# W1's score columns: from TensorE transposes and products to GpSimd products and VectorE sums, in a two-layer graph-attention kernel on eight cores

## The chip, the cores and the metric

One Trainium2 chip, all eight of its cores. Each core works on two of the sixteen graphs by itself; nothing is exchanged between cores. The metric is the device time in microseconds of the slowest core for one execution. The engines are TensorE (PE; its weight loads are listed as PEld), VectorE (DVE), ScalarE (ACT), GpSimd (POOL) and SyncE (SP), which here only issues DMAs.

## The reference

x is 16 graphs x 1024 nodes x 512 features, adj is 16 x 1024 x 1024 and sparse. There are two layers; each ends in a residual sum and a layer norm. Cut to what matters:

```python
# layer 0 (8 heads of 64)
Wh_r = leaky_relu((h @ W_r).reshape(B, H, N, d), 0.2)
e    = Wh_l @ a + swapaxes(Wh_r @ a, 2, 3)     # the row term drops out of the softmax
att  = softmax(where(adj > 0, e, NEG))
x    = layernorm(x + elu(att @ Wh_r))
# layer 1 (8 heads of 64)
h    = einsum('bnf,hfo->bhno', x, W)
s1   = einsum('bhno,ho->bhn', h, a1)
s2   = einsum('bhno,ho->bhn', h, a2)
e    = leaky_relu(s1[..., :, None] + s2[..., None, :], 0.2)
x    = layernorm(x + softmax(where(adj > 0, e, NEG)) @ h)
```

s1 and s2 are linear in x: s1 = x @ (W[h] @ a1[h]). So W @ a1 and W @ a2, 16 columns in all (8 heads, two vectors), can be worked out once from the weights and set beside W as columns of the projection. These are "W1's score columns". The change is about how they are computed.

## The kernel before

A core takes its two graphs (batches b = 0 and 1) as 8 tiles of 128 rows each. All the work of an engine stands in a list written out by hand, `ORDER`: one string for each engine, with names of stages and counts. Each engine runs its list strictly in order, and waits on semaphores between them. The items of each stage come from `streams()`.

Layer 0, for the 16 tiles n: SP loads a tile of x transposed (`load_xt`, ring of 4). ACT makes its high part `xT_hi` (`split_x`, L680), DVE the low part `xT_lo` (L879), and PE projects it by W_r with three products for each of 4 chunks (`first0` for tiles 0 and 1, `project0` L1163 to L1165 for the others). ACT applies the leaky ReLU (`leaky`, L689). POOL multiplies by the vector a (`leaky`, L563, into `rows_in`) and DVE sums over 64 (`score`, L892). The adjacency comes as int32 in 16 loads of 512 KB on ACT's queue (`load_adj`, L669), in a ring of two buffers: load m waits until mask m-2 is made. DVE makes each mask (`mask`, L885). When the 8 scores of a batch are there, the largest is found over tiles and partitions (`top0`, L920; `turn_top0`, `spread_top0`, PE and DVE), subtracted (L924), and ACT takes the exponential (`spread_top0`, L712). Then `weigh0` weights each head: POOL L571, ACT L719, DVE L930. PE sums over neighbours (`sum0`, L1215): 32 sums s of 16 matmuls each, 8 for each half of the heads of each batch. s = 0 needs 4 weighted heads and 8 masks, s = 16 needs 12 and 16. DVE divides each (`divide0`, L940 and L942) into `x_res` or `hp1`. PE runs at most three sums ahead of the divisions. ELU (ACT L730, L732, DVE L961), residual (POOL L584), statistics (DVE L968, L970; POOL L595, L597; DVE L976) and the norm (ACT L737) follow.

Layer 1 projects x again (`project1`, L1239 to L1247), now with W1 and its score columns. After that the long part of the kernel runs: `all1` (L1288) and `sums1` (L1312) on PE, and `gates` on DVE (L1039), 256 instructions that build gated adjacency tiles.

The part that changes is W1's preparation. SP loads W in 4 DMAs of 256 KB into `w1_raw` (rows 0 to 3 of `x_res`), and, once W_r is split, a1 and a2 as two rows of 2 KB into `a12` (row 8 of `x_res`). ACT and DVE split W1 into its high and low parts (`split_w1`, L694, L896). PE transposes W1 in four groups of 4 (`turn_w1`, L1179) through `ps_y`, ACT copies them to `w1_t` (rows 4 to 7 of `x_res`, L702). PE turns a12 (`turn_a`, L1171), DVE lays it out by heads (L901), and PE multiplies (`weigh_w1`, L1187, 16 products) into `ps_wa`. ACT and DVE split these 64 numbers a partition (`low_w1`, L706, L906), and `w1_ready` then reaches 2. The first `sum0`, the first `divide0` (it writes over W1's rows) and `load_rows` (x for the residual, in rows 8 to 11) wait for that.

Of the kernel before, what the change touches and what calls it, by code (L numbers as in the profile page):

```python
# [1349 lines left out]
```

## Time and profile before

| | us |
|---|---|
| three runs | 386.4, 386.74, 387.8 |
| median | 386.74 |
| span of the profiled execution on its slowest core (core 4) | 386.1 |
| spans of the eight cores in it | 382.3 to 386.1 |
| PE busy, of the span | 370.2 (96%) |
| DVE busy | 305.6 (79%) |
| POOL busy | 263.3 (68%) |
| ACT busy | 260.5 (67%) |
| PE clock granted, mean of the core | 0.992 |

The span is that from the core's first to its last instruction. The median of the runs is 0.6 us above the profiled span; no other time of the profiled execution is given. "Busy" counts only work; an engine that stands in a semaphore wait is idle. A row of the timeline gives the start, the length, the engine, the line and the operation, and in square brackets the idle time just before it with what ended it. Rows with "x2" and more are runs of instructions merged into one.

### The profile page before, as it was taken

The numbers are of one execution on the slowest core, as the hardware profiler recorded it, in microseconds if no ns is written. First come the engines' busy times: TensorE is split into PE (matmuls) and PEld (weight loads), VectorE is DVE, ScalarE is ACT, GpSimd is POOL, SyncE is SP. The second block draws the span as 40 slices with busy tenths as digits, with TensorE's granted clock in tenths as the row PEclk, the third lists the DMA queues.
The fourth block names the chain that finished last, engine by engine and source line by source line (L and its number), as shares of the span: only waits on it lengthen the run. The fifth ranks groups of instructions, "written<-read, shape, count | busy, mean of one in ns | idle before, by whom it ended". The sixth has DMA issues, their size and how long they took to land.

```text
span 386.1 us, 7919 instructions; the slowest of 8 cores (382.3 to 386.1 us)
## 1 busy us (share of the span) xinstructions
PE 370.2 (96%) x2827; PEld 356.4 (92%) x2827; DVE 305.6 (79%) x580; ACT 260.5 (67%) x737; POOL 263.3 (68%) x270
## 2 busy tenths in 40 slices
PE   8899999999999999999999999999999999999980
PEld 6688789999999998999999999999999999999980
DVE  2567688888868662338799889999999999998984
ACT  4455254065572764675667789699998888978994
POOL 2425377377826265533359799998998999988672
PEclk9999999999999999999999999999999999999996
DMA  7889757613468616321000000000000410000005
GB/s 191 222 190 248 223 146 203 180 40 109 110 201 235 220 55 180 96 67 43 2 2 2 3 0 3 0 2 3 1 2 29 145 48 27 31 29 19 11 29 190
DMA packets 19899, 34.11 MB, mean 88 GB/s; under 512 B 6034, under 2 KB 6034, under 8 KB 19860
## 3 DMA queue, kind: packets, MB, share of 16 engines
q1 hardware_dynamic: 17556, 25.21, 23.0%
q10 hardware_dynamic: 2304, 8.39, 7.5%
q8 instruction: 23, 0.38, 0.4%
q14 instruction: 16, 0.13, 0.1%
HBM read 25.20 MB, written 8.39 MB: 87 GB/s over the span
## 4 chain that ended last, share of the span: by engine, by line
PE 78%; DVE 12%; DMA 6%; issue 2%; ACT 1%; POOL 0%; ACTq 0%; DVEq 0%; POOLq 0%
PE ps_four L1312 14%; PE ps_pair L1288 13%; PE ps_y L1312 13%; PE ps_y L1215 8%; DVE gate L1039 6%; DMA hh<-adjT 5%; PE ps_pair L1215 4%; PE ps_four L1163 2%; PE ps_four L1165 2%; PE ps_four L1164 2%; PE ps_y L1239 2%; PE ps_y L1247 2%; PE ps_y L1246 2%; PE ps_y L1245 2%; PE ps_y L1241 2%; PE ps_y L1240 2%
## 5 line engine op out<-in xcount | busy, mean ns | idle before, releaser
L1039 DVE SCALAR_TENSOR_TENSOR gate<-ps_four,fac,at 128x512 fp32r<-128x512 f32 x256 | 172.0, 741 | 8.7 <-PE ps_y L1312 7.9
L1288 PE MATMUL ps_pair<-xs,at 128*128 128x260 f32 x512 | 72.4, 283 | 0.0
L1312 PE MATMUL ps_four<-xs,gate 128*128 128x260 f32 x512 | 68.4, 283 | 0.3 <-DVE gate L1039 0.3
L1312 PE MATMUL ps_y<-xs,gate 128*128 128x260 f32 x496 | 67.3, 282 | 0.0
L1288 PEld LDWEIGHTS ps_pair<-xs,at 128*128 128x128 f32 x512 | 66.8, 188 | 0.4
L1312 PEld LDWEIGHTS ps_four<-xs,gate 128*128 128x128 f32 x512 | 64.5, 188 | 0.7 <-DVE gate L1039 0.5
L1312 PEld LDWEIGHTS ps_y<-xs,gate 128*128 128x128 f32 x496 | 63.7, 188 | 0.5
L824 ACT ACTIVATE ax<-ps_pair,fac 128x130 f32<-128x130 f32 x128 | 40.4, 374 | 15.9 <-PE ps_pair L1288 15.7
L625 POOL TENSOR_TENSOR xs<-xw,xs 128x1040 fp32r<-128x1040 f32 x16 | 35.9, 2243 | 19.8 <-ACT xs L809 19.8
L642 POOL TENSOR_TENSOR ev<-ev,ax 128x520 f32<-128x520 f32 (+1 forms) x32 | 37.9, 1184 | 7.2 <-ACT ax L824 3.1
L639 POOL TENSOR_TENSOR ev<-ev 128x520 f32<-128x520 f32 (+1 forms) x32 | 35.0, 1095 | 2.7 <-ACT ev L845 2.6
L861 ACT ACTIVATE ev<-ev,rden 128x64 f32<-128x64 f32 x124 | 33.1, 357 | 2.6 <-DVE rden L1082 2.5
L571 POOL TENSOR_TENSOR xw<-wh,frp 128x520 f32<-128x520 f32 x16 | 19.6, 1239 | 20.4 <-ACT frp L712 13.5
L584 POOL TENSOR_TENSOR x_res<-x_res,rows_in 128x512 f32<-128x512 f32 x16 | 21.4, 1353 | 17.3 <-DMA x_res<-x 15.8
L737 ACT ACTIVATE x_res<-x_res,nbias,rstd 128x512 f32<-128x512 f32 x31 | 23.7, 809 | 12.5 <-DVE nbias L976 12.4
L563 POOL TENSOR_TENSOR rows_in<-wh,a_bc 128x512 f32<-128x512 f32 x16 | 20.5, 1298 | 16.6 <-ACT wh L689 8.9
L656 POOL TENSOR_TENSOR x_res<-x_res,ev 128x256 f32<-128x256 f32 (+1 forms) x32 | 23.1, 728 | 8.0 <-ACT ev L861 8.0
L842 ACT ACTIVATE ev<-ps_four,fac 128x130 f32<-128x130 f32 x64 | 22.0, 376 | 7.8 <-PE ps_four L1312 5.3
L680 ACT ACTIVATE xT_hi<-hh 128x512 fp32r<-128x512 f32 x16 | 10.1, 629 | 23.7 <-PE ps_four L1165 8.0
L619 POOL TENSOR_TENSOR xw<-hh,p 128x780 f32<-128x780 f32 x16 | 24.4, 1525 | 0.6
L879 DVE TENSOR_TENSOR xT_lo<-hh,xT_hi 128x512 fp32r<-128x512 f32 x16 | 14.4, 903 | 12.3 <-ACT xT_hi L680 12.2
L1163 PE MATMUL ps_four<-w,xT_hi 128*128 128x512 f32 x56 | 22.7, 406 | 1.0 <-DVE xT_lo L879 1.0
(168 smaller groups left out, 828.0 us busy)
## 6 DMA issues: line engine op xcount, KB each, us to landing
hh<-adjT ACTq DMA_DIRECT2D x16, 512.0 KB, 5.2
x_res<-x_scratch SPq DMA_DIRECT2D x24, 256.0 KB, 4.2
hh<-xT SPq DMA_DIRECT2D x16, 256.0 KB, 5.8
x_res<-x SPq DMA_DIRECT2D x16, 256.0 KB, 4.8
x_scratch<-x_res SPq DMA_DIRECT2D x16, 256.0 KB, 2.4
out<-x_res SPq DMA_DIRECT2D x16, 256.0 KB, 2.1
x_res<-W_r SPq DMA_DIRECT2D x4, 256.0 KB, 6.1
x_res<-W SPq DMA_DIRECT2D x4, 256.0 KB, 8.3
```

The lines of the kernel that those rows point to most:

```text
L619: pool.tensor_tensor(xw[:, 0:S, :, :], hh[b][:, 0:S, h, :].unsqueeze(2).broadcast_to([P, S, 2, C]), p12[b][:, 0:S, :, h].unsqueeze(3).broa ...
L625: pool.tensor_tensor(xs[:, n % Q, :, 1:4:2, :], xw[:, :, :, :], xs[:, n % Q, :, 0:4:2, :].bitcast(F32), ALU.subtract).then_inc(xs_ready, 1)
L639: pool.tensor_tensor(e[:, :, 0:2, :], e[:, :, 0:2, :], e[:, :, 2:4, :], ALU.add).then_inc(ev2_ready, 1)
L642: pool.tensor_tensor(e[:, :, 0:2, :], e[:, :, 0:2, :], ax[n // 2 % 2][:, 0:tiles(m), head, :, :], ALU.add).then_inc(ax_added, 1)
L737: act.activation(r, r, ACT.Identity, scale=rstd[i][:, c:c + 1], bias=nbias[i][:, c:c + 1]).then_inc(normed, 1)
L824: ins = act.activation(ax[j % 2][:, i, e, :, :], ps_ax[:, e * 2 * C:(e + 1) * 2 * C].rearrange("p (a c) -> p a c", a=2), ACT.Copy, scale=f ...
L861: ins = act.activation(e[:, i, 3, 0:d], e[:, i, 2, 0:d], ACT.Copy, scale=rden[m % EV][:, i:i + 1])
L1039: ins = dve.scalar_tensor_tensor(out=gate[m % 2][:, u, :], in0=ps_b[m % 2], scalar=fac[b][:, 0, u, h:h + 1], in1=at32[:, u, half * NH:(hal ...
L1163: pe.matmul(y, hi[:, k, :], w0_hi[:, k, :], start=(k == 0), stop=False)
L1215: mm = pe.matmul(ps_sum[s % 3][:, 0:Q * C], at0[b][:, j, c * P:(c + 1) * P], xs0[:, j, part, g * Q:(g + 1) * Q, :], start=(j == 0 and part ...
L1288: mm = pe.matmul(ps_ax[:, 0:4 * C], at32[:, u, c * P:(c + 1) * P], xs[:, s:s + 2, u, 2:4, :].rearrange("p s a c -> p s (a c)"), start=(u = ...
L1312: mm = pe.matmul(gated_sum(M)[:, 0:4 * C], gate[m % 2][:, u, i * P:(i + 1) * P], xs[:, (b * H + h) % Q, u, :, :].rearrange("p a c -> p (a ...
```

## The change

W1's score columns leave PE. `turn_w1`, `turn_a`, PE's `weigh_w1`, ACT's copies to `w1_t`, and POOL's head mask `hsel` go. In their place a1 and a2 are loaded as 128 equal rows each (two DMAs of 256 KB, in rows 4 and 5 of `x_res`, with no wait ahead of them), POOL multiplies one chunk of W1 by one vector (8 products of 128x512, into rows 6 and 7 in turn), and DVE sums each over 64 into 8 numbers a partition (8 reductions, `sum_w1`). The copies and differences that follow (`low_w1`) stay, but read SBUF in place of PSUM.

```diff
-        w1_t = x_res[:, KC:2 * KC, :]
-        a12 = x_res[0:2, T, :]
+        a12 = [x_res[:, KC + i, :] for i in range(2)]
+        w1_a = [x_res[:, KC + 2 + i, :] for i in range(2)]
...
-                sp.wait_ge(w0_ready, KC)
                 for i, vec in enumerate((a1, a2)):
-                    sp.dma_start(a12[i:i + 1, :], vec.rearrange("h (o z) -> z (h o)", z=1)).then_inc(a12_loaded, 16)
+                    sp.dma_start(a12[i], vec.rearrange("h (o z) -> z (h o)", z=1).broadcast_to([P, H * d])).then_inc(a12_loaded, 16)
...
                 if m == 0:
-                    sp.wait_ge(w1_ready, 2)
                     sp.wait_ge(pick_ready, 1)
...
+            def weigh_w1(v, k):
+                n = v * KC + k
+                pool.wait_ge(w1_loaded, 16 * KC)
+                pool.wait_ge(a12_loaded, 32)
+                if n - 1 > 0:
+                    pool.wait_ge(wa_done, n - 1)
+                pool.tensor_tensor(w1_a[n % 2], w1_raw[:, k, :], a12[v], ALU.mult).then_inc(w1_a_ready, 1)
...
+            def sum_w1(v, k):
+                n = v * KC + k
+                dve.wait_ge(w1_a_ready, n + 1)
+                dve.tensor_reduce(wa[:, k, v, :], w1_a[n % 2].rearrange("p (h o) -> p h o", h=H), AX.X, ALU.add).then_inc(wa_done, 1)
...
-            def turn_a(_, __):
-            def turn_w1(_, q):
-            def weigh_w1(_, k):
...
                 s = (2 * b + g) * T + c
-                if s == 0:
-                    pe.wait_ge(w1_ready, 2)
```

The first `divide0` keeps its wait for `w1_ready`. The lists of all five engines are written anew, from the first stage to the last. A line of the list of VectorE shows the kind of edit:

```diff
-        "load_w0 split_x*2 load_w0*3 split_x*4 score*2 split_w1 split_x mask split_x mask score*2 split_x mask split_x "
+        "load_w0 split_x*2 load_w0*3 split_x*4 score*4 split_x*2 split_w1 sum_w1 mask*2 split_x sum_w1*2 split_x score*2 "
```

**GpSimd, from the first score product to the first eight weighted heads.** `rows_in<-wh,a_bc` are the score products of layer 0, `xw<-wh,frp` the weighted heads. Before:

```order
L563 TENSOR_TENSOR rows_in<-wh,a_bc 128x512 x8
L571 TENSOR_TENSOR xw<-wh,frp 128x520 x4
L563 TENSOR_TENSOR rows_in<-wh,a_bc 128x512 x2
L571 TENSOR_TENSOR xw<-wh,frp 128x520 x3
L563 TENSOR_TENSOR rows_in<-wh,a_bc 128x512
L571 TENSOR_TENSOR xw<-wh,frp 128x520
```

After (the new products are L549, `x_res<-x_res`):

```order
L540 TENSOR_TENSOR rows_in<-wh,a_bc 128x512 x5
L549 TENSOR_TENSOR x_res<-x_res 128x512 x3
L540 TENSOR_TENSOR rows_in<-wh,a_bc 128x512
L549 TENSOR_TENSOR x_res<-x_res 128x512 x2
L540 TENSOR_TENSOR rows_in<-wh,a_bc 128x512 x2
L549 TENSOR_TENSOR x_res<-x_res 128x512 x3
L556 TENSOR_TENSOR xw<-wh,frp 128x520 x4
L540 TENSOR_TENSOR rows_in<-wh,a_bc 128x512 x3
L556 TENSOR_TENSOR xw<-wh,frp 128x520 x4
```

Five of the eight new products stand ahead of batch 0's last score product, and all eight ahead of its first weighted head.

**VectorE, up to the largest score of batch 1 (`top_in`) and its subtraction (`frp<-frp,ps_pair`).** `at32b<-hh` are masks of batch 1. Before, with the last of the masks ahead of `top_in`:

```order
L885 TENSOR_SCALAR at32b<-hh 128x1024
L940 RECIPROCAL rden_1<-ps_y 128x4
L942 TENSOR_TENSOR x_res<-ps_y,rden_1 128x4x64
L892 TENSOR_REDUCE frp<-rows_in 128x8
L885 TENSOR_SCALAR at32b<-hh 128x1024
L892 TENSOR_REDUCE frp<-rows_in 128x8
L920 TENSOR_REDUCE top_in<-frp 128x8
```

After:

```order
L866 TENSOR_SCALAR at32b<-hh 128x1024
L873 TENSOR_REDUCE frp<-rows_in 128x8
L920 RECIPROCAL rden_1<-ps_y 128x4
L922 TENSOR_TENSOR x_res<-ps_y,rden_1 128x4x64
L873 TENSOR_REDUCE frp<-rows_in 128x8
L900 TENSOR_REDUCE top_in<-frp 128x8
L866 TENSOR_SCALAR at32b<-hh 128x1024
L892 TENSOR_REDUCE top_one<-ps_pair 8x1
```

Counted from the start, 14 masks stand ahead of batch 1's `top_in` before and 12 after. Two more (the 13th and the 14th) now stand between it and the subtraction.

**ScalarE, from the split of the score columns (`w<-...` of 16 columns) to the exponential of batch 1 (`frp<-frp`).** `hh<-adjT` are the adjacency loads, `wh<-ps_four` the leaky ReLU. Before:

```order
L706 ACTIVATE w<-ps_pair 128x4x16
L719 ACTIVATE xs_sum<-xw 128x8x65
L689 ACTIVATE wh<-ps_four 128x8x64 x2
L669 DMA hh<-adjT 128x1024 x2
...
L689 ACTIVATE wh<-ps_four 128x8x64 x3
L669 DMA hh<-adjT 128x1024 x4
L719 ACTIVATE xs_sum<-xw 128x8x65
L712 ACTIVATE frp<-frp 128x64
```

After:

```order
L700 ACTIVATE xs_sum<-xw 128x8x65 x3
L665 ACTIVATE xT_hi<-hh 128x512
L700 ACTIVATE xs_sum<-xw 128x8x65
L687 ACTIVATE w<-wa 128x4x16
L674 ACTIVATE wh<-ps_four 128x8x64 x3
L654 DMA hh<-adjT 128x1024 x3
L674 ACTIVATE wh<-ps_four 128x8x64
L654 DMA hh<-adjT 128x1024 x3
L693 ACTIVATE frp<-frp 128x64
```

The split of the score columns moved behind all eight weighted heads of batch 0 and the last `split_x`, and the last six adjacency loads stand behind it.

## Rows read from the trace of the kernel before

**Rows 1.** Busy time in five stretches: engine busy (instructions), clock, DMA share, GB/s.
```profile
20.00:58.62 38.62, 37.74 (x191) 31.30 (x190) 28.09 (x40) 17.97 (x31) 17.86 (x15) 1.00 0.75 204
58.62:93.60 34.98, 34.45 (x272) 33.54 (x271) 30.82 (x71) 14.69 (x26) 23.29 (x22) 1.00 0.41 120
93.60:160.00 66.40, 65.94 (x544) 65.04 (x543) 41.45 (x106) 38.26 (x85) 35.40 (x41) 1.00 0.57 165
160.00:386.00 226.00, 214.91 (x1754) 213.15 (x1753) 197.43 (x356) 181.04 (x584) 179.25 (x176) 0.99 0.10 31
```

**Rows 2.** Waits of PE from 55 us on: for whom, us, times, longest.
```profile
PE ps_pair L1197 <- DVE top_in L920: 0.5, 1, 0.5
PE ps_four L1312 <- DVE gate L1039: 0.3, 1, 0.3
PE ps_y L1239 <- DVE xT_lo L987: 0.2, 1, 0.2
```

**Rows 3.** Chain that ended last, 23 to 50 us, in time: start, us, what.
```profile
23.60 0.87 PE ps_y L1179 x8
...
28.14 0.34 PE ps_pair L1171 x4
...
48.62 0.80 PE ps_pair L1187 x8
49.42 0.33 PE ps_four L1163
49.75 0.23 PE ps_four L1164
```

**Rows 4.** Groups by form, GpSimd, 0 to 60 us: busy, mean ns, idle before.
```profile
L563 POOL TENSOR_TENSOR rows_in<-wh,a_bc 128x512 f32<-128x512 f32 x10 | 13.0, 1315 | 15.3 <-ACT wh L689 8.9 <-DVE frp L892 6.3
```

**Rows 5.** Timeline of VectorE and GpSimd, 35 to 57 us.
```profile
35.63 0.69 DVE L885 TENSOR_SCALAR at<-hh 128x1024 fp32r<-128x1024 int32 x1
...
37.06 2.80 POOL L563 TENSOR_TENSOR rows_in<-wh,a_bc 128x512 f32<-128x512 f32 x2 [3.85 <-DVE frp L892]
...
38.86 1.54 DVE L885 TENSOR_SCALAR at<-hh 128x1024 fp32r<-128x1024 int32 x1
40.33 1.27 DVE L892 TENSOR_REDUCE frp<-rows_in 128x8 f32<-128x512 f32 x2
...
46.56 2.17 POOL L571 TENSOR_TENSOR xw<-wh,frp 128x520 f32<-128x520 f32 x2 [6.70 <-ACT frp L712]
...
52.83 2.79 POOL L563 TENSOR_TENSOR rows_in<-wh,a_bc 128x512 f32<-128x512 f32 x2
...
54.49 0.67 DVE L892 TENSOR_REDUCE frp<-rows_in 128x8 f32<-128x512 f32 x1
...
56.71 3.01 DVE L885 TENSOR_SCALAR at32b<-hh 128x1024 fp32r<-128x1024 int32 x2
```

**Rows 6.** Timeline, 58 to 96 us: PE's first sums, and the chain to its 17th.
```profile
58.62 4.04 PE L1215 MATMUL ps_y<-xs_sum,at 128*128 128x260 f32 x32
...
72.35 0.69 DVE L885 TENSOR_SCALAR at32b<-hh 128x1024 fp32r<-128x1024 int32 x1 [1.54 <-DMA hh<-adjT]
...
74.10 0.68 DVE L885 TENSOR_SCALAR at32b<-hh 128x1024 fp32r<-128x1024 int32 x1
...
78.61 0.26 ACT L712 ACTIVATE frp<-frp 128x64 f32<-128x64 f32 x1 [2.76 <-DVE frp L924]
...
78.94 2.52 POOL L571 TENSOR_TENSOR xw<-wh,frp 128x520 f32<-128x520 f32 x2 [6.77 <-ACT frp L712]
...
92.04 1.30 DVE L930 TENSOR_TENSOR xs_sum<-xw,xs_sum 128x520 fp32r<-128x520 f32 x2
...
93.60 2.10 PE L1215 MATMUL ps_y<-xs_sum,at32b 128*128 128x260 f32 x16
95.54 2.10 PE L1215 MATMUL ps_pair<-xs_sum,at32b 128*128 128x260 f32 x16
```

**Rows 7.** The line of the adjacency loads, L669: from issue to landing.
```profile
DMA to landing us min/median/max: 3.5/5.2/7.9
```

More of the change, by code:

```diff
@@ L21 @@
     "tensor": (
[15 rows of a table removed]
-    "scalar": (
-        "load_w0 split_x*2 load_w0*3 split_x leaky load_adj split_x pick split_x load_adj leaky split_x leaky split_w1 "
-        "turn_w1*2 split_x*2 load_adj leaky*2 load_adj leaky*2 split_x*2 load_adj turn_w1*2 split_x leaky load_adj*2 "
-        "split_x load_adj split_x spread_top0 load_adj weigh0 leaky split_x leaky weigh0*2 split_x low_w1 weigh0 leaky*2 "
[19 rows of a table removed]
-    "vector": (
-        "load_w0 split_x*2 load_w0*3 split_x*4 score*2 split_w1 split_x mask split_x mask score*2 split_x mask split_x "
-        "mask score turn_a score split_x mask score*2 top0 mask split_x turn_top0 split_x spread_top0 mask weigh0 mask "
[13 rows of a table removed]
-    "gpsimd": (
[9 rows of a table removed]
[13 rows of a table added]
+    "scalar": (
+        "load_w0 split_x*2 load_w0*3 split_x*3 leaky*3 load_adj*2 split_x split_w1 leaky*2 split_x*3 leaky*2 load_adj*2 "
+        "leaky split_x*2 load_adj*2 split_x*2 spread_top0 load_adj leaky load_adj weigh0*2 split_x leaky pick weigh0 "
[17 rows of a table added]
+    "vector": (
+        "load_w0 split_x*2 load_w0*3 split_x*4 score*4 split_x*2 split_w1 sum_w1 mask*2 split_x sum_w1*2 split_x score*2 "
+        "sum_w1*2 mask*2 split_x score sum_w1 score top0 split_x turn_top0 spread_top0 mask*2 split_x weigh0*2 split_x "
+        "mask split_x score weigh0*2 mask score*2 weigh0*2 sum_w1*2 low_w1 divide0 mask split_x divide0*2 mask score "
[12 rows of a table added]
+    "gpsimd": (
[8 rows of a table added]
     "sync": (
-        "load_w0 load_xt*2 load_w0*3 load_xt*4 load_w1 load_xt*10 load_rows*4 store_x1*4 load_rows*4 store_x1*4 "
-        "load_rows*4 load_x1*8 store_x1*4 load_rows*4 store_x1*4 load_x1*8 load_residual*4 store1*2 load_residual*2 "
-        "store1*2 load_residual*2 store1*12 "),
+        "load_w0 load_xt*2 load_w0*3 load_xt*4 load_w1 load_xt*10 load_rows*4 store_x1*3 load_rows store_x1 load_rows*3 "
+        "store_x1*4 load_rows*4 load_x1*6 store_x1*3 load_rows*2 store_x1 load_rows*2 load_x1*2 store_x1*4 load_x1*8 "
+        "load_residual*4 store1*4 load_residual*4 store1*12 "),
 }
@@ L125, in streams @@
         "pick": [(0, 0)],
-        "turn_w1": [(0, k) for k in range(KC)],
         "spread_top0": batches,
@@ L139, in streams @@
         "score": tiles,
-        "turn_a": [(0, 0)],
         "mask": tiles,
@@ L162, in streams @@
         "project0": [(0, 2), (0, 3), (0, 4), (0, 5), (0, 6), (0, 7), (1, 0), (1, 1), (1, 2), (1, 3), (1, 4), (1, 5), (1, 6), (1, 7)],
-        "weigh_w1": [(0, k) for k in range(KC)],
+        "weigh_w1": [(v, k) for v in range(2) for k in range(KC)],
+        "sum_w1": [(v, k) for v in range(2) for k in range(KC)],
         "sum0": [(b, (g, t)) for b in range(B) for g in range(2) for t in range(T)],
@@ L290, in program @@
         emin = [ps_four[:, i, :] for i in range(3)]
-        ps_w = [ps_y[:, i, :] for i in range(2)]
-        ps_a = ps_ax[:, 0:2 * KC].rearrange("p (k v) -> p k v", k=KC)
-        ps_wa = ps_ax[:, 2 * KC:2 * KC + 2 * KC * H].rearrange("p (k c) -> p k c", k=KC)
+        wa_cols = wa[:, :, :, :].rearrange("p k v h -> p k (v h)")
         ps_turn = [ps_xt, ps_four[:, 3, :].rearrange("p (k n) -> p k n", k=KC)]
@@ L539, in _ @@
             pool.memset(top_diag[:, :], 0.0).then_inc(const_ready, 1)
-            pool.memset(hsel[:, :, :], 1.0).then_inc(hsel_ready, 1)
-            for i in range(2):
-                pool.wait_ge(hsel_ready, i + 1)
-                s = 1 - 2 * i
-                pool.affine_select(out=hsel[:, :, :], in_=hsel[:, :, :], compare_op=ALU.is_ge, fill=0.0, base=(d - 1) * i,
-                                   pattern=[[s * P, KC], [-s * d, H]], channel_multiplier=s).then_inc(hsel_ready, 1)
             pool.wait_ge(w0_ready, KC)
@@ L1113, in stats1 @@
                 statistics((B + b) * T + t, x_res[:, slot(b, t), :])
-            run("vector", {"load_w0": load_w0, "split_x": split_x, "mask": mask, "score": score, "split_w1": split_w1, "turn_a": turn_a, "low_w1": low_w1, "top0": top0,
+            run("vector", {"load_w0": load_w0, "split_x": split_x, "mask": mask, "score": score, "split_w1": split_w1, "sum_w1": sum_w1, "low_w1": low_w1, "top0": top0,
                  "turn_top0": lambda b, _: turn_top(b), "turn_top1": lambda b, _: turn_top(B + b), "spread_top0": spread_top0,
@@ L1166, in project0 @@
                 mm.then_inc(projected, 1)
-            def turn_a(_, __):
-                pe.wait_ge(a12_loaded, 32)
-                for q in range(KC):
-                    mm = pe.transpose(ps_a[:, q, :], a12[:, q * P:(q + 1) * P], ident[0:2, 0:2])
-                mm.then_inc(a12_turned, 1)
-            def turn_w1(_, q):
-                pe.wait_ge(w1_loaded, 16 * KC)
-                if q >= 2:
-                    pe.wait_ge(w1_t_ready, q - 1)
-                for k in range(KC):
-                    mm = pe.transpose(ps_w[q % 2][:, k * P:(k + 1) * P], w1_raw[:, k, q * P:(q + 1) * P], ident[:, :])
-                mm.then_inc(w1_turned, 1)
-            def weigh_w1(_, k):
-                if k == 0:
-                    pe.wait_ge(w1_t_ready, KC)
-                    pe.wait_ge(a_cols_ready, 1)
-                for q in range(KC):
-                    mm = pe.matmul(ps_wa[:, k, :], w1_t[:, q, k * P:(k + 1) * P], a_cols[:, q, :, :].rearrange("p v h -> p (v h)"),
-                                   start=(q == 0), stop=(q == KC - 1))
-                mm.then_inc(wa_done, 1)
             def turn_top(n):
```

27 lines of the change are left out of this document (8 added, 19 removed), and 106 rows, old and new, of the table ORDER.

## The prediction

> **What bounds the kernel now.** I read the busy time by stretches first. From 20 us to the end of the projections at 58.62 us PE is busy 37.74 of 38.62 us, from there to 93.6 us 34.45 of 34.98, and to 160 us 65.94 of 66.40 [rows 1]. VectorE is second: 28.09, 30.82 and 41.45 us in the same stretches. The list of PE's waits says the same: after 55 us it waits three times, 1.0 us in all [rows 2]. So the time is PE's work, and PE's list is not held up. A microsecond taken from PE early is a microsecond at the end, as long as no other engine is then late. The chain of waits shows which work goes: W1's transposes and products lie on it [rows 3].
>
> **What PE loses.** Two pieces of 8 transposes at 0.87 us, the turn of a1 and a2 at 0.34 us, four pieces of products at 0.80 us [rows 3]: 2 x 0.87 + 0.34 + 4 x 0.80 = 5.3 us. The first projection matmul behind such a piece takes 0.33 in place of 0.23 us (the rows at 49.42 and 49.75 [rows 3]), with about six such places 0.6 us. Together **5.9 us**, all ahead of the second sum of layer 0. This is the most that the change can give.
>
> **What GpSimd gains in work.** Eight products of 128x512. The score product of the same size takes 1.32 us in the mean [rows 4], so 8 x 1.32 = 10.5 us. GpSimd sat idle 15.3 us ahead of these score products [rows 4] and 6.70 us ahead of the first weighted head [rows 5], so it has room. But five new products stand ahead of the last score product, 5 x 1.32 = 6.6 us. It ended at 37.06 + 2.80 = 39.9 us after 3.85 us of idle [rows 5], so it comes some 2 to 3 us later or, with waits on VectorE, at the old time. The exponential and the first weighted head come when they did: 45 to 46 us, against 46.56 [rows 5].
>
> **What VectorE gains.** Eight reductions of the same form as the scores', which take 1.27 / 2 = 0.63 us in a row [rows 5], so 5.1 us, less 0.2 for the layout of a1 and a2. VectorE has 28.1 us of work in the 38.6 us ahead of the first sum [rows 1]. Two masks of 3.0 us together at 56.71 [rows 5] belong to batch 1 and now stand behind that sum. That leaves 28.1 - 3.0 + 4.9 = 30.0 us of work. If PE's whole 5.9 us were realised only 38.6 - 5.9 = 32.7 us would be there for it, 92% full, on an engine that waits for loads, for ScalarE and for GpSimd in between.
>
> Such work is also lengthened by GpSimd. A mask takes 0.69 us at 35.63 but 1.54 us at 38.86, while GpSimd works from 37.06 to 39.86 [rows 5]: 0.85 us more. A reduction at 54.49 takes 0.67 us under GpSimd's work of 52.83 to 55.62 [rows 5], as always. So the new reductions are safe and the masks and low parts are not. Each of the new products can lengthen one of them, from 0 to 8 x 0.85 = 6.8 us. I take three, 2.6 us, since four of the eight masks and about six low parts stand among the products and many fall in between. (The Trainium skill, "SBUF — State Buffer", section "SBUF: two separate sides", says that the two engines share a port pair as an exclusive lock, held for a whole instruction, against VectorE operations with two SBUF inputs or in a two-port mode. By that rule, which speaks against moving work to GpSimd here, each collision would cost up to a whole product and the sum could be nearer the upper end; the trace agrees in kind, with 0.85 us.)
>
> So VectorE needs 30.0 + 2.6 = 32.6 us, and of its 10.5 us of waits (38.6 - 28.1) I keep 3.0, for the masks' loads and the first half of the chain of the largest score. The first sum then starts at 20 + 32.6 + 3.0 = **55.6 us, 3.0 us earlier** than at 58.62. Bounds: 5.9 us earlier with nothing in the way, 1.2 us later with all eight collisions (4.2 more).
>
> **What now follows the first sum.** PE no longer waits for `w1_ready`, but the first division does, and PE runs three sums ahead. A sum takes 1.94 us (93.60 to 95.54 [rows 6]), so the fourth wants its division by 55.6 + 5.8 = 61.4 us. The split of the score columns on ScalarE stands behind all eight weighted heads and the last tile. GpSimd brings those from 45.5 us on: eight at 1.1 to 1.3 us and three score products, with three waits for VectorE of about half a microsecond, until 59 us. Then come ScalarE and VectorE: about 60.3 us, the division by 61. That fits without a stall, with 0.5 us to spare.
>
> **The chain that decides, as I read it,** is that of batch 1's largest score. Before, the 13th mask waited 1.54 us for its load until 72.35, the 14th stood at 74.10, the exponential at 78.61, and GpSimd started at 78.94. The 12th weighted head was ready at 92.04 + 1.30 = 93.34, and PE's 17th sum started at 93.60 [rows 6]. From GpSimd's start to that sum are 14.7 us, in which GpSimd has four weighted heads, four residual sums and two roots nearly end to end. The order after has the same pieces there. So the 17th sum can't start sooner than GpSimd's start + 14.7, and the gain of the kernel is at most what that start gains.
>
> The start hangs on the 14th mask, which now stands just ahead of the subtraction, with the last load's issue ahead of the exponential. Loads go two deep, so mask 10 -> load 12 -> mask 12 -> load 14 -> mask 14. Mask 10 stands behind the split of the score columns and three divisions: 60.3 us + 3 x 0.6 + a mask and a low part (1.3 to 2.2, say 1.9) + itself (0.7 to 1.5, say 1.2) = 65.2 us. Each step is a landing and a mask. Landings take 3.5 to 7.9 us, 5.2 in the median [rows 7]; I take 4.6, under the median, since the eight loads of x for the residual and of x transposed are over by then. So 65.2 + 2 x (4.6 + 0.7) = 75.8 us, with 0.9 us for the subtraction and the exponential **76.7 us, against 78.94: 2.2 us earlier**. With 5.2 us each the gain is 1.0, with 3.5 it is PE's own 3.0 or more.
>
> **Later work.** From 93.6 us PE is busy 99% until 160 us, and then 214.91 of 226 us with VectorE at 197.43 [rows 1]. Nothing there waits for a clock time, so a shift is carried through. The new lists reorder layer 1 but neither add nor take work. In the new list of PE the broadcast of a unit's scores (`spread`) stands at the last possible place, just ahead of a unit's first sum, in 13 of 32 units, against 8 before; each may cost VectorE about a quarter of a microsecond of a slack that is some 13%. Bounds from -1 to +1 us; I take 0, the value of a list that is held up for 0.3 us in all by gates [rows 2].
>
> **Sum.** Span 386.1 - 2.2 = 383.9 us. The median of the runs is 0.6 us above the profiled span, so **384.5 us**.
>
> **Rivals.**
> - *The full gain.* Collisions are few, loads land in 3.5 to 4 us, and the first sum starts between 52.7 and 55 us with the 17th keeping step. For it: PE's share of the chain, and VectorE's slack of 10.5 us. Against it: the 92%. Gain 3.2 to 5.9 us: 380.9 to 383.5, about 382.6. Chance 0.21.
> - *The loads decide.* The first sum comes 2 to 4 us earlier, but the 14th mask comes at its old time (74.10 [rows 6]) plus 1 to 3 us, because its two predecessors wait 5.2 us or more each; PE stands idle for 1 to 3 us ahead of the 17th sum. For it: the 1.54 us wait at 72.35. Gain -1 to 1 us: 386.5. Chance 0.24.
> - *VectorE becomes the bound: slower.* In 26 to 55 us each new product lengthens a mask or low part by 0.85 us: 6.8 in place of 2.6 us, so the first sum starts at 55.6 + 4.2 = 59.8 us. The split of the score columns and the masks behind it shift with it, so GpSimd's start comes to 76.7 + 4.2 = 80.9, which is 2.0 us late: 388.7. It decides from six collisions on. Chance 0.13.
> - *The change doesn't do what it says* (W1 lands too late, the products wait). Before, its transposes started at 23.60 [rows 3] without a wait, and no product is due before about 26 us; the two loads of 256 KB are 0.5 MB at 204 GB/s [rows 1], 2.6 us. Within the spread of the others.
>
> **How the numbers follow.** The forecast with its own spread (gain 1.0 to 3.2 us, 383.5 to 385.7) has a chance of 0.42, the full gain 0.21, the loads 0.24, VectorE 0.13. The measurement of this kernel tells about 0.5% from no change, 1.9 us, so below 384.8. Of the forecast 0.30 lie below it: faster 0.30 + 0.21 = 0.51. Within: 0.12 + 0.24 = 0.36. Slower: 0.13. The range reaches into both outer cases, 381.8 to 388.0, and leaves out about 0.1 on either side.
>
> **What would show it.** PE's first sum at 55.6 us (52.7 to 59.8); the new products at 1.32 us; the new reductions at 0.63 us; masks or low parts over 1.4 us among the products, three of them; the division without a stall of PE at its fourth sum; GpSimd's start after batch 1's exponential at 76.7 us; PE idle 1 to 2 us between 70 and 92 us, since it arrives sooner than the 12th head; the 17th sum at 91.4 us; from there the same distance to the end as before. Wrong would be: waits of PE in layer 1 over 1 us (then the new lists count), or an idle PE ahead of the first sum on account of `xT_lo` (then VectorE is the bound).

## The result, and the profile after

| | before | after |
|---|---|---|
| median of four runs, us | 387.11 (386.4 to 387.8) | 405.29 (404.61 to 405.62) |
| ratio, 95% interval | | 1.047 (1.045 to 1.049) |
| span, slowest core | 386.1 (core 4) | 403.7 (core 3) |
| PE's first sum, its 17th sum, first and last gated sum, us | 58.6, 93.6, 182.4, 375.2 | 70.6, 108.4, 197.4, 393.5 |
| the same on core 4 | 58.6, 93.6, 182.4, 375.2 | 65.2, 102.9, 192.2, 388.5 |

The change makes the kernel 18 us slower; the forecast was 384.5 us with a range to 388.0. Three stretches hold the loss. The first sum comes 12.0 us later on core 3 and 6.6 us later on core 4 than it did on the slowest core before. From it to the 17th sum are 37.8 and 37.7 us, against 35.0 (that is core 4; 33.8 to 34.3 on the seven others). From the first to the last gated sum of layer 1 are 196.1 and 196.3 us, against 192.8. All medians and ratios here leave out the executions in the chip's slower state, which took 13 us and more longer.

A ratio is to the kernel before, timed beside the runs it is compared with; it took 387.1 us beside the kernel after and the runs n1 to n4, 388.9 beside n5 to n8, and 388.3 beside o1 to o4. So a difference between the kernel after and a run of the later groups is uncertain by up to 0.5%.

Busy time in stretches, core 3 after the change; the rows answer to [rows 1]:

```profile
20.00:70.62 50.62, 36.45 (x138) 27.44 (x136) 39.32 (x43) 16.15 (x26) 32.55 (x25) 0.87 0.59 177
70.62:108.42 37.80, 35.32 (x271) 33.61 (x272) 34.43 (x75) 15.59 (x28) 24.47 (x22) 1.00 0.38 120
```

and the same stretch up to the first sum on core 4, the same core as in [rows 1]:

```profile
20.00:65.23 45.23, 34.63 (x141) 26.29 (x139) 41.62 (x43) 16.35 (x27) 34.33 (x25) 0.96 0.62 183
```

On core 4 VectorE, the third engine figure, is busy 41.62 of 45.23 us, where it had 28.09 of 38.62. GpSimd, the fifth, went from 17.86 to 34.33 us. PE has 34.63 us of work in 45.23: it is no longer the bound. Its waits on core 3, whole execution (compare [rows 2]: 1.0 us in all from 55 us on):

```profile
PE ps_four L1143 <- DVE xT_lo L860: 12.5, 5, 6.1
PE ps_y L1170 <- DVE x_res L922: 1.8, 4, 1.2
PE ps_y L1170 <- DVE at L866: 1.8, 1, 1.8
...
PE ps_pair L1243 <- ACT ax L805: 1.0, 1, 1.0
```

It waits for the low part of x, just the row that the prediction named as a sign that VectorE is the bound. Of the 12.5 us, 6.1 stand behind a late x tile (below); core 4, which has no late tile, waits 8.2 us for low parts. VectorE's work by forms, core 4, from 20 us to the first sum; then GpSimd's in the same stretch ([rows 4] has 1315 ns for L563, now L540):

```profile
L860 DVE TENSOR_TENSOR xT_lo<-hh,xT_hi 128x512 fp32r<-128x512 f32 x10 | 14.4, 1446 | 2.0 <-ACT xT_hi L665 2.0
L866 DVE TENSOR_SCALAR at<-hh 128x1024 fp32r<-128x1024 int32 x8 | 11.0, 1399 | 0.0
L873 DVE TENSOR_REDUCE frp<-rows_in 128x8 f32<-128x512 f32 x10 | 6.6, 675 | 1.3 <-POOL rows_in L540 1.3
...
L882 DVE TENSOR_REDUCE wa<-x_res 128x8 f32<-128x512 f32 x6 | 3.9, 671 | 0.0
```

```profile
L540 POOL TENSOR_TENSOR rows_in<-wh,a_bc 128x512 f32<-128x512 f32 x11 | 14.6, 1354 | 6.3 <-ACT wh L674 5.0 <-DVE frp L873 1.3
L549 POOL TENSOR_TENSOR x_res<-x_res 128x512 f32<-128x512 f32 x8 | 12.7, 1598 | 6.1 <-DVE wa L882 6.1
L556 POOL TENSOR_TENSOR xw<-wh,frp 128x520 f32<-128x520 f32 x6 | 8.4, 1425 | 3.5 <-ACT frp L693 2.2 <-DVE xs_sum L910 1.3
```

The same view of before has these two groups:

```profile
L879 DVE TENSOR_TENSOR xT_lo<-hh,xT_hi 128x512 fp32r<-128x512 f32 x10 | 8.4, 841 | 6.2 <-ACT xT_hi L680 6.1
L885 DVE TENSOR_SCALAR at<-hh 128x1024 fp32r<-128x1024 int32 x8 | 6.3, 793 | 1.7 <-DMA hh<-adjT 1.6
```

The reductions keep their 0.67 us. Masks went from 793 to 1399 ns and low parts from 841 to 1446: 8 x 0.606 + 10 x 0.605 = 10.9 us more VectorE time for the same 18 instructions. The timeline of core 3 shows how (compare the masks of 0.69 and 1.54 us in [rows 5]); VectorE first, then GpSimd:

```profile
40.63 1.50 DVE L860 TENSOR_TENSOR xT_lo<-hh,xT_hi 128x512 fp32r<-128x512 f32 x1
42.05 1.27 DVE L873 TENSOR_REDUCE frp<-rows_in 128x8 f32<-128x512 f32 x2
43.24 1.26 DVE L882 TENSOR_REDUCE wa<-x_res 128x8 f32<-128x512 f32 x2
44.42 3.38 DVE L866 TENSOR_SCALAR at<-hh 128x1024 fp32r<-128x1024 int32 x2
47.72 1.75 DVE L860 TENSOR_TENSOR xT_lo<-hh,xT_hi 128x512 fp32r<-128x512 f32 x1
```

```profile
40.28 3.00 POOL L549 TENSOR_TENSOR x_res<-x_res 128x512 f32<-128x512 f32 x2 [1.31 <-DVE wa L882]
43.24 2.34 POOL L540 TENSOR_TENSOR rows_in<-wh,a_bc 128x512 f32<-128x512 f32 x2
45.54 3.38 POOL L549 TENSOR_TENSOR x_res<-x_res 128x512 f32<-128x512 f32 x2
```

GpSimd works from 40.28 to 48.92 almost without a gap, so no mask or low part of that time finds it idle: 1.50, 2 x 1.69 and 1.75 us. Its own two products at 45.54 also take 1.69 us each.

The wait also passes through the largest score of batch 0. On core 4 the last of its score products ends at 42.78 us (39.86 before), but VectorE sums it only at 47.79, behind two masks, a low part and two reductions, and the first weighted head starts at 51.50 (46.56 before; 56.87 on core 3):

```profile
40.45 2.33 POOL L540 TENSOR_TENSOR rows_in<-wh,a_bc 128x512 f32<-128x512 f32 x2
...
51.50 2.61 POOL L556 TENSOR_TENSOR xw<-wh,frp 128x520 f32<-128x520 f32 x2 [2.17 <-ACT frp L693]
```

```profile
47.79 0.67 DVE L873 TENSOR_REDUCE frp<-rows_in 128x8 f32<-128x512 f32 x1
```

The other part of core 3's delay is an x tile. ScalarE waits for it, and PE behind that:

```profile
30.48 0.63 ACT L665 ACTIVATE xT_hi<-hh 128x512 fp32r<-128x512 f32 x1 [6.21 <-DMA hh<-xT]
```

```profile
31.89 0.80 PE L1143 MATMUL ps_four<-w,xT_hi 128*128 128x512 f32 x1 [6.14 <-DVE xT_lo L860]
32.48 0.63 PE L1144 MATMUL ps_four<-w,xT_hi 128*128 128x512 f32 x1
32.91 0.63 PE L1145 MATMUL ps_four<-w,xT_lo 128*128 128x512 f32 x1
...
35.55 0.39 PE L1143 MATMUL ps_four<-w,xT_hi 128*128 128x512 f32 x1
35.78 0.40 PE L1144 MATMUL ps_four<-w,xT_hi 128*128 128x512 f32 x1
```

Behind the wait of 6.14 us the matmuls start 0.43 us apart until about 35 us, then 0.23: PE ran at its lower level, 1.2 GHz, for some 3 us (the granted clock is 0.50 in each microsecond from 31 to 35 us, 0.74 over 30 to 40 us). The loads of a1 and a2 take 8.3 and 10.7 us from issue to landing on this core, and the longest adjacency load 12.7 us, against 7.9 in [rows 7].

### The profile page after: what moved, and what is told of

Read it like the earlier page. It is cut to its first block and busy times, and to the rows that moved or that the text cites. A ratio compares the mean times of both kernels' runs of the same rounds, so it can differ in the third digit from the quotient of the medians.

```text
span 403.7 us, 7825 instructions; the slowest of 8 cores (398.9 to 403.7 us)
## 1 busy us (share of the span) xinstructions
PE 371.2 (92%) x2775; PEld 353.0 (87%) x2775; DVE 321.8 (80%) x587; ACT 259.2 (64%) x733; POOL 275.8 (68%) x275
## 5 line engine op out<-in xcount | busy, mean ns | idle before, releaser
L1243 PE MATMUL ps_pair<-xs,at 128*128 128x260 f32 x512 | 74.3, 287 | 1.0 <-ACT ax L805 1.0
L1243 PEld LDWEIGHTS ps_pair<-xs,at 128*128 128x128 f32 x512 | 66.6, 188 | 2.3 <-issue 1.4
L1143 PE MATMUL ps_four<-w,xT_hi 128*128 128x512 f32 x56 | 24.4, 436 | 12.5 <-DVE xT_lo L860 12.5
L569 POOL TENSOR_TENSOR x_res<-x_res,rows_in 128x512 f32<-128x512 f32 x16 | 21.3, 1352 | 18.9 <-DVE rows_in L941 10.9
L556 POOL TENSOR_TENSOR xw<-wh,frp 128x520 f32<-128x520 f32 x16 | 20.5, 1296 | 14.4 <-ACT frp L693 9.5
L860 DVE TENSOR_TENSOR xT_lo<-hh,xT_hi 128x512 fp32r<-128x512 f32 x16 | 17.7, 1108 | 15.5 <-ACT xT_hi L665 15.4
L540 POOL TENSOR_TENSOR rows_in<-wh,a_bc 128x512 f32<-128x512 f32 x16 | 20.7, 1309 | 13.1 <-DVE frp L873 7.4
L1143 PEld LDWEIGHTS ps_four<-w,xT_hi 128*128 128x128 f32 x56 | 11.4, 204 | 17.3 <-DVE xT_lo L860 15.0
```

Source lines behind the costliest of these rows:

```text
L1143: pe.matmul(y, hi[:, k, :], w0_hi[:, k, :], start=(k == 0), stop=False)
L1243: mm = pe.matmul(ps_ax[:, 0:4 * C], at32[:, u, c * P:(c + 1) * P], xs[:, s:s + 2, u, 2:4, :].rearrange("p s a c -> p s (a c)"), start=(u = ...
```

## The experiments

The first four tell the lists from the method; "columns" are W1's score columns.

**n2_new_late.** The kernel before, with the new lists of all engines from the ninth x tile of layer 1 on. No other edit.

```diff
-B[k]                        # each engine's list of the kernel before
+B[k][:cut] + A[k][cut:]     # its first part, then the list after the change
```

> The kernel before, with nothing changed but the lists behind the eighth projection of layer 1, which are those of the changed kernel. Theory A: about 3.4 us slower than before, 390.5 us, the first gated sum at 182.4 us as before and 196 us from there to the last. Theory B: 387 us. Waits of PE in the record stay under 2 us by either, since the lost time was spread over many short gaps.

390.78 us, ratio 1.009 (1.006 to 1.011): 3.3 us slower. Its stretch between the gated sums is 196.1 us (before 192.8). The new list of layer 1 alone is slower, though it has the same pieces. Of the 3.3 us the list of waits shows only one that stands out:

```profile
PE ps_pair L1289 <- ACT ax L825: 1.0, 1, 1.0
```

The rest is in PE's own busy time, 194.7 against 192.6 us for the same 1571 matmuls, at a granted clock of 1.00 in both. About 0.9 of the 3.3 us lies behind the 30 broadcasts of a unit's scores (`spread`): from each to the next matmul are 7.8 us in all, against 6.9.

**n1_old_late.** The reverse: the kernel after the change, with the old lists from the same place on.

> The changed kernel, with the lists of before for all that follows the eighth projection of layer 1 (on GpSimd: behind the masks' narrow copies, on SyncE: behind the stores of x1). What comes ahead is untouched. Theory A (the new order of layer 1 costs by itself): PE's gated sums run from first to last in 192.8 us as before in place of 196.3, so the kernel is about 3.4 us faster than the changed one, about 402 us. Theory B (layer 1 is only shifted and the loss is all from the first 110 us): no change, 405 us.

403.23 us, ratio 1.042 (1.038 to 1.046), gated stretch 193.4 us. The stretch gives back 2.7 us, the time 2 us of 18; the intervals allow 3.3 us too.

**n3_no_cols.** All new lists, but no work for the columns at all (a constant takes their place, so the second layer's scores aren't the reference's).

```diff
-    sp.dma_start(a12[i], ... .broadcast_to([P, H * d]))
-    pool.tensor_tensor(w1_a[n % 2], w1_raw[:, k, :], a12[v], ALU.mult)
-    dve.tensor_reduce(wa[:, k, v, :], w1_a[n % 2]...)
+    pool.memset(wa[:, :, :, :], 0.01)
```

> The changed kernel without W1's score columns: no loads of a1 and a2, no products on GpSimd, no reductions on VectorE; the 64 numbers a partition are a constant. The layer-1 scores are wrong for that reason. All lists stand as in the changed kernel. It tells what the new lists cost with nothing added. Theory A (the work added to VectorE and GpSimd, and the two loads, are the loss ahead of the first sum): x tile 6 lands at 26 to 27 us, the masks and low parts collide less, the first sum starts near 55 us in place of 65 to 70, and the kernel takes 390 to 393 us (the layer-1 order still costs 3.4). Theory B (the order itself is the loss, masks ahead of low parts): the first sum at 61 us or later, over 396 us.

396.39 us, ratio 1.024 (1.021 to 1.027). So the new lists lose 9 us though nothing is added and PE is 5.9 us lighter. The time is that of Theory B, but not the place: first sums stand at 56.6 to 59.1 us, no later than before. On core 7 the 17th comes 38.8 us later and the gated stretch is 196.4 us. Masks and low parts are lengthened already, on core 7 to 1032 and 915 ns, on the seven others to 1067 to 1192 and 967 to 1004. Core 6:

```profile
L863 DVE TENSOR_TENSOR xT_lo<-hh,xT_hi 128x512 fp32r<-128x512 f32 x10 | 9.9, 1001 | 4.4 <-ACT xT_hi L668 4.4
L869 DVE TENSOR_SCALAR at<-hh 128x1024 fp32r<-128x1024 int32 x8 | 9.2, 1164 | 0.3 <-DMA hh<-adjT 0.3
```

**o1_old_no_cols.** The same with the old lists.

> The lists of the kernel before, the score columns' work left out altogether (their values are a constant, so the second layer's scores are not the reference's): no transposes and products on TensorE, no products on GpSimd, no loads of a1 and a2. Theory A (the old lists are good and the loss of the run with the method in them is the method's own): first sum 52.5 to 55 us, since TensorE has 5.9 us less to do, and a time of 382 to 384. Theory B (with TensorE lighter, VectorE, the loads or GpSimd hold the first sum at 57 us or later whatever the list): 385 to 388.

388.26 against 388.33 us, ratio 1.000 (0.998 to 1.001). This is a telling run: with the whole of PE's work on the columns gone and the lists unchanged but for the removed entries, the kernel gains nothing. On cores 4 and 6 the first sum does come early, at 54.67 and 55.49 us (before 58.62 and 57.73), and their last gated sums end 4.9 and 2.7 us earlier: there PE's time is time at the end. How much of it is open, as the profiles of two executions differ too: in n2_new_late, which is the kernel before up to there, core 4 has its first sum at 56.79 us. On cores 0, 3 and 5 of o1 it comes at 59.9 to 60.3 us, later than before on any core (59.02 at most), and the slowest core sets the time. The rows of core 0:

```profile
41.07 0.69 DVE L875 TENSOR_SCALAR at<-hh 128x1024 fp32r<-128x1024 int32 x1 [2.41 <-DMA hh<-adjT]
...
45.08 0.39 PE L1167 MATMUL ps_pair<-top_diag,ones_sq 128*128 128x8 f32 x2 [1.42 <-DVE top_diag L903]
...
52.31 0.69 DVE L875 TENSOR_SCALAR at<-hh 128x1024 fp32r<-128x1024 int32 x1 [3.16 <-DMA hh<-adjT]
...
54.27 0.50 PE L1152 MATMUL ps_four<-w,xT_hi 128*128 128x512 f32 x1 [1.63 <-DVE xT_lo L869]
```

and its windows:

```profile
30.00:40.00 10.00, 10.00 (x45) 7.99 (x44) 6.71 (x9) 3.32 (x6) 5.60 (x5) 1.00 0.99 232
40.00:50.00 10.00, 7.11 (x26) 5.28 (x25) 6.19 (x12) 2.64 (x5) 3.00 (x3) 0.83 0.80 202
```

The DMA engines are 99% busy from 30 to 40 us. The masks wait 2.41 and 3.16 us for their adjacency, everything behind them on VectorE waits too, and PE with it; its clock then falls to 0.83 in the slice. On the four cores whose first sum stands at 59 us or later VectorE waits 4.1 to 6.3 us for adjacency, on cores 4 and 6 0.8 and 2.2. Before, VectorE's waits on core 3 from 20 to 58 us already had this row, with PE held up for 0.9 us in all:

```profile
DVE at L885 <- DMA hh<-adjT: 3.3, 3, 2.5
```

One more thing than PE's work differs here. `load_rows` no longer waits for `w1_ready`, so the first four loads of x for the residual (256 KB each) start at 42.1 to 45.7 us, where they stood at 53.5 to 56.7. Core 0 before, and in this run (16 loads, first and last start):

```profile
L489 SPq DMA_DIRECT2D x_res<-x x16: 328/432/706, 53.8 to 127.4; - x16
L481 SPq DMA_DIRECT2D x_res<-x x16: 327/348/1293, 45.0 to 130.9; - x16
```

They are under way together with the load behind the wait of 3.16 us; the wait of 2.41 us ends before they start. No run puts them back, so "taking work from PE gains nothing" is not shown for the old lists with the old place of these loads. In the kernel after they start at 56.8 us or later, and no mask ahead of the first sum waits for a load on any core.

The next two price the method in the old lists, the two behind them GpSimd's products alone.

**n8_method.** Old lists and the method: four products ahead of batch 0's last score products, in idle stretches of GpSimd, and four between those and the weighted heads; a1 and a2 loaded behind x tile 7.

```diff
-        "leaky*8 weigh0*4 ..."
+        "leaky*3 weigh_w1*2 leaky*3 weigh_w1*2 leaky*2 weigh_w1*4 weigh0*4 ..."
```

> The method alone: the lists of before, from which PE's and ScalarE's steps for W1 are taken out, with the eight products in GpSimd's idle stretches (2 behind the third score product, 2 behind the sixth, 4 behind the eighth) and the eight reductions in pairs behind scores, behind the largest score and behind the first masks; a1 and a2 loaded behind x tile 7. Theory A (the method is sound and the new lists are the loss): the first sum at 56 to 58 us, 383 to 387 us. Theory B (taking 5 us more on VectorE and 10 us on GpSimd in this stretch costs more than PE's 5.9 us): the first sum later than 60 us, over 389 us.

398.12 us, ratio 1.024 (1.022 to 1.026), first sums 64.3 to 68.9 us. On core 7 it takes 33.7 us from the first to the 17th sum (before 33.8 to 35.0) and 283.7 from there to the end of the last gated sum (281.6 on core 4 before), so nearly all of this loss is ahead of the first sum: Theory B. Part of it is the place of the products: with four of them ahead of the weighted heads, the first weighted head on core 7 starts 3.8 us behind its exponential (56.38 and 52.56), 0.3 us before. GpSimd's products on core 7:

```profile
L561 POOL TENSOR_TENSOR x_res<-x_res 128x512 f32<-128x512 f32 x8 | 11.4, 1445 | 12.9 <-DMA x_res<-a 6.9 <-DVE wa L894 5.9
```

**o2_no_loads.** The same, with a1 and a2 as constants written by GpSimd at the start (the columns are then not the reference's).

> The method in the old lists as in the run before, but a1 and a2 are constants that GpSimd writes at the start, with no load of 2 x 256 KB (the score columns are not the reference's). It shows what these loads cost. If the products' waits for the loads and the crowding of the x tiles make the loss: 388 to 392, no wait of GpSimd for a load ahead of its products, first sum at 58 to 61 us. If the sharing between GpSimd and VectorE makes it: 395 to 398, first sum 63 to 67, masks and low parts still at 1.0 us and more in the mean.

395.73 us, ratio 1.019 (1.017 to 1.022), first sums 63.4 to 66.3. By the ratios the loads cost 0.5%, 2 us (the two intervals overlap), and products and reductions 2.0% over o1_old_no_cols, 7.6 us. The products now wait for nothing but the reductions, and PE for the end of the largest score (core 4):

```profile
L559 POOL TENSOR_TENSOR x_res<-x_res 128x512 f32<-128x512 f32 x8 | 14.0, 1772 | 6.3 <-DVE wa L892 6.3
```

```profile
PE ps_pair L1168 <- DVE top_diag L904: 4.4, 1, 4.4
```

**o3_spare8.** The kernel before, columns on PE, with eight more products on GpSimd that nobody reads, at the places of the change.

```diff
+            def spare(_, k):
...
+                pool.tensor_tensor(x_res[:, T + 1, :], w1_raw[:, k % KC, :], w1_raw[:, k % KC, :], ALU.mult)
-        "leaky*8 weigh0*4 ..."
+        "leaky*5 spare*3 leaky spare*2 leaky*2 spare*3 weigh0*4 ..."
```

> The kernel before, with eight additional GpSimd products of 128x512 that nobody reads, at the places in GpSimd's list that the products have after the change (five ahead of batch 0's last score product, eight ahead of its first weighted head). Score columns stay on TensorE; nothing is added to VectorE and no load is added. Theory A (GpSimd's work lengthens VectorE's masks and low parts by its own length where they meet): masks and low parts go from 0.8 to 1.1 us in the mean and more, GpSimd's products to 1.5 us, the first sum comes at 62 to 66 us, 391 to 395 us in all. Theory B (the products cost only where GpSimd's own list is late, 10.5 us less its idle time): masks and low parts stay at 0.8 us, first sum at 59 to 61, 387 to 389 us.

393.14 us, ratio 1.013 (1.010 to 1.016), first sums 61.0 to 63.7. VectorE on core 4:

```profile
L893 DVE TENSOR_TENSOR xT_lo<-hh,xT_hi 128x512 fp32r<-128x512 f32 x10 | 9.5, 949 | 5.7 <-ACT xT_hi L694 5.7
L899 DVE TENSOR_SCALAR at<-hh 128x1024 fp32r<-128x1024 int32 x8 | 8.3, 1036 | 0.0
```

8 x 0.243 + 10 x 0.108 = 3.0 us of lengthening, in a kernel in which VectorE still has gaps. The time is that of Theory A; the first sums lie around its lower end, and the lengthening falls somewhat short of it. In the kernel after, masks and low parts go on to 1.4 us.

**o4_spare16.** Each of those products twice.

> As the last, but each of the additional products is made twice: 16 products, 21 us of GpSimd's work. Theory A: twice the rise and more, since GpSimd's list itself becomes the bound ahead of the first weighted head: masks and low parts at 1.3 us in the mean, first sum at 70 to 76 us, 400 to 406 us. Theory B: masks and low parts at 0.8 to 0.9 us, the first sum moves by GpSimd's list alone, to 66 to 70 us, 394 to 399.

398.65 us, ratio 1.026 (1.023 to 1.030), first sums 66.8 to 68.5. Twice the products, twice the loss. But masks (1066 ns) and low parts (962) hardly rise further. The second eight delay GpSimd's own list: VectorE waits 6.6 us for score products, 1.0 in o3_spare8. First sum and time are those of Theory B, the masks lie between the two.

The last four take single suspects out of the kernel after.

**n4_no_products.** No products; the reductions sum raw rows of W1, with the loads kept (the columns aren't the reference's).

> The changed kernel without the eight products on GpSimd; the eight reductions stay where they are and read W1's rows as loaded, so the score columns lack a1 and a2 and the layer-1 scores are wrong. The loads of a1 and a2 stay. Against the kernel without columns it tells VectorE's part and the loads' part from GpSimd's. Theory A (the collisions of the products with masks and low parts count, about 0.85 us each on six of them, and with the chain product, reduction, product): the first sum 5 us sooner than in the changed kernel, about 399 us. Theory B (VectorE's 5 us of reductions and the late tile are the loss, the products are hidden): within 1 us of the changed kernel.

399.75 us, ratio 1.032 (1.030 to 1.034), Theory A. Core 6, with masks and low parts back near 1.0 us:

```profile
L865 DVE TENSOR_TENSOR xT_lo<-hh,xT_hi 128x512 fp32r<-128x512 f32 x10 | 9.6, 968 | 8.5 <-ACT xT_hi L670 8.5
L871 DVE TENSOR_SCALAR at<-hh 128x1024 fp32r<-128x1024 int32 x8 | 8.5, 1089 | 0.0
```

So reductions and loads cost 0.8% in the new lists (over n3_no_cols), and the products 1.5%: 6 us. Cores 2, 5 and 6, where a tile is late with the loads still there, have PE waits of 5.7 to 6.8 us for it.

**n5_a_later.** The kernel after, with a1 and a2 loaded behind x tile 7.

```diff
+                if n == 7:
+                    for i, vec in enumerate((a1, a2)):
+                        sp.dma_start(a12[i], ... .broadcast_to([P, H * d]))
```

> The changed kernel, with the two loads of a1 and a2 (256 KB each) issued behind the load of x tile 7 in place of ahead of tile 6. Theory A (they delay tile 6, which landed at 30.5 us on the slowest core and let PE wait 6.1 us, with 1.9 us more for a slow clock behind it): the slow cores come to the time of the quick ones, the first sum at 65 us on all, 399.5 us in place of 405. Theory B (the adjacency loads issued at the same time delay it): no change of tile 6, 405 us. The third possibility, that the products then start late, would show as idle GpSimd ahead of its first new product over 2.4 us.

404.32 us, ratio 1.039 (1.036 to 1.042). The eight first sums draw together at 63.8 to 66.6 us, as Theory A has it, but the time stays near Theory B's. PE waits at most 4.5 us at a time for a low part. ScalarE still waits 4.8 to 6.2 us for a tile on every core, a later one, while VectorE has other work in its list. The late tile cost 0.8% by the ratios, 3 us, but only 1.0 us by the times. VectorE stays at 1401 and 1442 ns on core 6, as in the kernel after.

**n6_low_first.** The kernel after, with the low parts ahead of the masks beside them.

> The changed kernel, with one edit in VectorE's list: at three places the low part of the next x tile stands ahead of the pair of masks in place of behind it. Theory A (a low part behind masks, whose loads or port are late, lets PE wait 3.7 and 2.6 us on the quick cores, 0.4 and 4.2 on the slowest): these waits shrink to under 1 us each and the first sum comes 4 to 6 us sooner, about 400 us. Theory B (VectorE is full, so that the order moves the wait to the masks ahead of the first sum): under 1.5 us gained.

406.78 us, ratio 1.046 (1.043 to 1.050): no gain, Theory B. PE's waits for low parts fall to 4.2 to 7.2 us a core (7.5 to 11.8 in the kernel after), and core 7 has this in their place:

```profile
PE ps_pair L1159 <- DVE top_in L905: 3.0, 2, 2.4
```

With VectorE this full, its order here only chose who waits.

**n7_kept_busy.** The kernel after, with 96 idle transposes on PE ahead of x tiles 6, 8 and 10.

> The changed kernel, with PE turning the identity 48, 12 and 36 times (0.1 us each) ahead of its waits for x tiles 6, 8 and 10. Nothing else. Theory A (the waits cost twice, since the clock is granted at half for 3 to 5 us behind each long one: a projection matmul takes 0.43 us there in place of 0.23): the projections of tiles 6 and 10 take 2.8 us in place of 4.6 and 5.3, about 3 us faster on the slowest core, 402 us. Theory B (the clock behind the waits costs nothing, since VectorE is late anyway): within 1 us.

404.48 us, ratio 1.040 (1.038 to 1.043). The granted clock is 1.00 in each slice from 20 to 60 us on core 2, against 0.92, 0.74, 0.94, 0.72 on core 3 after the change. First sums stand at 65.1 to 70.7 us, as in the kernel after (65.2 to 70.6). By the ratios the low clock cost 0.7%, near Theory A's 3 us, by the times 0.8 us, Theory B; the first sums speak for Theory B.

## Why the prediction was wrong

**In sums.** From o1_old_no_cols the loss goes in steps, in ratios of the median: products and reductions 2.0%, their loads 0.5% (n8_method), the new lists 2.3% (n8_method to the change), 4.7% in all, 18 us. The steps follow from run to run, so their sum checks nothing; that the lists cost 2.4% in n3_no_cols as well does. By the profiles of the slowest cores, 7.1 us apart, the lists' part is 2.0 us ahead of the first sum, 4.1 from it to the 17th (37.8 against 33.7 in n8_method) and 2.7 in the gated stretch, less 1.7 in between and at the end. Why the stretch to the 17th sum is longer in the new lists is open.

**Where the forecast went off.** Its span of 383.9 us was missed by 19.8: the first sum 15.0 us (55.6 against 70.62), the stretch to the 17th sum 2.0 us, layer 1 3.3 us. Of the 15.0 us on core 3, 6.7 are VectorE's work (39.3 against 32.6) and 8.3 its waits (11.3 against 3.0); on core 4, 9.0 and 0.6.

**What bounds the kernel: half right.** PE was the bound, and o1 has 4.9 and 2.7 us arriving at the end of two cores. "As long as no other engine is then late" was the step that I didn't price: I kept 3.0 us for waits from the trace of one core, and other cores waited longer for loads. This was in the rows: a DMA share of 0.75 as a mean of 38 us, and 1.54 us of waiting for adjacency. On core 3 after the change it was an x tile, 6.2 us.

**PE's 5.9 us, the 1.32 us of a product, the 0.63 us of a reduction.** The reductions measured 0.67. The products are at 1.60 us on core 4, not 1.32: GpSimd loses time in the same meetings.

**The step that failed: "Each of the new products can lengthen one of them, from 0 to 8 x 0.85 = 6.8 us. I take three, 2.6 us."** Measured are 10.9 us. The size of a meeting was about right (0.85 us; a mask of 1.69 shows 1.0); the number was not, and the new lists had no term at all ahead of the first sum. Before, the means of 793 and 841 ns say that about three of the 18 masks and low parts met GpSimd's work ((6.3 - 8 x 0.69 + 8.4 - 10 x 0.68) / 0.85). After, by the same reckoning, 15 do: (11.0 - 5.5 + 14.4 - 6.8) / 0.85. The runs split the rise. Taking 0.69 and 0.68 us as the price without a meeting, the 18 are lengthened by 2.1 us before (mean of the eight cores; 1.2 to 3.0), 6.6 with the new lists alone (n3; 5.1 to 7.2), 6.8 with the reductions added (n4; 6.1 to 7.4), and 12.8 with the products too (11.7 to 13.4). So the new lists bring 4.5 us, the reductions next to nothing, and the products 6.0, seven meetings and not three. The lists' 4.5 us alone cost nothing ahead of the first sum (n3), where VectorE still had room for them; with reductions and products in the same stretch it hadn't. In the old lists the same eight products bring 3.3 us (o3; 5.4 in all): what a product costs depends on how full GpSimd and VectorE are around it. A bound that goes by VectorE's instructions would have held: 18 x 0.85 = 15 us, 2.4 of which core 4 pays before already. With 30.0 + 10.9 us the sum of the prediction gives 40.9 us of work, and the trace of core 4 has 41.6. The rest of it, waits of 3.0 us, was near the 3.6 us of core 4, but core 3 had 11.3.

**"The exponential and the first weighted head come when they did: 45 to 46 us"** failed with it: 51.5 us on core 4 and 56.9 on core 3. On core 4 the last score product came when the prediction had it (42.8 us, 2.9 us later than before), but its sum waited 5 us for its turn on VectorE.

The Trainium skill, "SBUF — State Buffer", section "SBUF: two separate sides", holds that one engine keeps the shared ports for a whole instruction and the other stands still. The rows agree with that in kind: masks of 0.69 us stand in GpSimd's gaps (79.58, 88.41 and 90.76 on core 3), those beside its work take 1.3 to 1.7. A mask of 0.68 us at 43.03 on core 4 of o3_spare8 stands among three products that follow each other, but it starts just where the first of them ends (43.07), so it doesn't speak against the rule.

**The 17th sum.** The chain wasn't the loads' here. Core 3, VectorE ahead of batch 1's exponential, answering to [rows 6]:

```profile
88.27 0.22 DVE L900 TENSOR_REDUCE top_in<-frp 128x8 f32<-128x64 f32 x1
...
90.76 0.69 DVE L866 TENSOR_SCALAR at32b<-hh 128x1024 fp32r<-128x1024 int32 x1
91.37 0.22 DVE L904 TENSOR_TENSOR frp<-frp,ps_pair 128x64 f32<-128x64 f32 x1
```

```profile
92.26 2.08 POOL L556 TENSOR_TENSOR xw<-wh,frp 128x520 f32<-128x520 f32 x2 [4.74 <-ACT frp L693]
```

VectorE is without a gap from 75.70 to 92.1, so neither mask 13 nor 14 waits for its load; they wait for their turn. GpSimd starts at 92.26, 21.6 us behind the first sum where the forecast had 76.7 - 55.6 = 21.1 and before had 20.3. From there to the 17th sum it is 16.2 us, not 14.7, with a weighted head and residual sums lengthened too. The division by the fourth sum, "without a stall", held: PE waited 0.2 us for it on cores 3 and 4.

**"I take 0" for layer 1** was the second miss, with bounds of 1 us where n2 measured 3.3 (and n1 2 to 2.7). PE's waits there stayed at about 1 us, so the sign that the prediction named doesn't show it. The time sits in PE's busy rows, as 194.9 us for what took 192.6. Some 0.9 us lie behind the broadcasts, of which the prediction saw that they stand later; the rest is open: one engine's new list doesn't fit with the old ones of the others, so the lists weren't tried apart.

**The rivals.** "VectorE becomes the bound" was the mechanism, at 388.7 us and a chance of 0.13. Its eight meetings, 6.8 us, were near the 6.0 of the products; what it lacked is the lists' 4.5 us and the late tile. "The loads decide" has the time of the kernel without the columns (388.3 us), but its first sum was to come early, and on the slowest cores it didn't. A version of this change that beats the kernel before wasn't found. It isn't ruled out either: n8_method holds its weighted heads behind four products, and its loads of x start early, which no run took out.
